# Graph attention layer with residual and layer norm: the stage ahead of the main loop rebuilt

## The diff under test

SyncE now loads x first, in four chunks of 3, 4, 4 and 5 tiles, and ScalarE's queue loads the weights `w_f` first of all. Each chunk of x has a scale of its own, and the scales are brought to one by `r_down` when `r` is cast. The float32 matmuls for `sl_wide` are gone: the left scores are picked from `s6` (now made after tile 6 of `r`), turned by one TensorE transpose, stored to DRAM and loaded back in all partitions by two broadcasting transfers. The masked relu becomes exponential first, then one VectorE operation (min with a cap, times adjacency), so the operation that makes `miss` is gone. Block 0's TensorE loop begins with the adjacency matmuls of eight inner tiles and keeps them eight ahead. The addition of 0.5 to `x_r` moves from ScalarE to GpSimd, behind the wait for the last adjacency transfer; `x_r` is issued after eight adjacency transfers have landed instead of four.

```diff
+CUT = (0, 3, 7, 11, 16)
+NC = len(CUT) - 1
-S6_AFTER = 3
+S6_AFTER = 6
+ROW_AFTER = 8
+EXP_AT = (14, 15)
+MASK_AT = (14, 15)
+LEAD = 8
...
         @block.sync
-            sp.dma_start(wsat[:], w_saT).then_inc(v_loaded, 16)
...
+            for c in range(NC):
+                sp.dma_start(x_t[:, :, cols(c)], xT[:, :, cols(c)]).then_inc(x_loaded[c], 16)
...
-            sp.wait_ge(adj_ready, NG)
+            sp.wait_ge(sl_in_rows, 1)
+            sp.dma_start(sl_dram, sl_rows[:]).then_inc(sl_stored, 16)
+            sp.wait_ge(sl_stored, 16)
+            for half, tiles in enumerate((slice(0, IT), slice(IT, JT))):
+                sp.dma_start(sl_wide[:, tiles.start * P:tiles.stop * P],
+                             sl_dram[tiles, :].rearrange("t p -> (t p)").partition_broadcast(P))\
+                  .then_inc(sl_ready[half], 16)
+            sp.wait_ge(adj_ready, 2 * NG)
             sp.dma_start(x_r[:], xrows).then_inc(rows_loaded, 16)
...
         @block.gpsimd
             top_of_x(0)
+            load_adj(0)
...
             pool.wait_ge(nsr_top_done, 1)
             nc.gpsimd.partition_all_reduce(shift[:], nsr_top[:], P, MAX).then_inc(shift_done, 1)
...
             for n in range(NB * NG - 3, NB * NG):
                 landed(n)
+            pool.wait_ge(rows_loaded, 16)
+            for g in range(NB):
+                rows = slice(g * IT, (g + 1) * IT)
+                nc.gpsimd.tensor_scalar(x_r[:, rows, :], x_r[:, rows, :], 0.5, None, ALU.add).then_inc(half_added, 1)
...
         @block.scalar
-            def exp_f(p, h, jt):
-                act.wait_ge(relu_done, 2 * p + h + 1)
-                nc.scalar.activation(f_32[:, jt % SF, :], f_32[:, jt % SF, :], ACT.Exp,
-                                     bias=expo_f[:, jt:jt + 1], scale=-(1.0 - LEAK)).then_inc(f32_done, 1)
+            def exp_f(b, jt):
+                nc.scalar.activation(f_32[:, jt % SF, :], sl_wide[:, bass.ds(b * IB, IB)], ACT.Exp,
+                                     bias=expo_b[:, jt:jt + 1], scale=-(1.0 - LEAK)).then_inc(exp_done, 1)
...
+            act.dma_start(w_f[:], w_rhs).then_inc(w_loaded, 16)
+            act.dma_start(wsat[:], w_saT).then_inc(v_loaded, 16)
...
+                if t == EXP_AT[0]:
+                    act.wait_ge(sl_ready[0], 16)
...
-                if p < IT + PRE:
-
-                    g = p - PRE
-                    act.wait_ge(rows_loaded, 16)
-                    nc.scalar.activation(x_r[:, g * IT:(g + 1) * IT, :], x_r[:, g * IT:(g + 1) * IT, :],
-                                         ACT.Copy, bias=0.5).then_inc(half_added, 1)
...
         @block.vector
-            def masked_relu(n, b, jt):
-                dve.wait_ge(miss_set, b * NG + jt // GJ + 1)
...
+            def masked_f(n, b, jt):
+                dve.wait_ge(exp_done, n + 1)
                 nc.vector.scalar_tensor_tensor(
...
+                    out=f_32[:, jt % SF, :], in0=f_32[:, jt % SF, :], scalar=cap[:, jt:jt + 1],
+                    in1=adj[:, bass.ds((b * JT + jt) * IB, IB)],
+                    op0=ALU.min, op1=ALU.mult).then_inc(f32_done, 1)
...
             def pair(p, b, jt):
 
-                relus(p, b, jt)
-                if not isinstance(p, int) or p >= PRE + 2:
+                if not isinstance(p, int) or p >= PRE:
                     low_part(p - 2, (jt - 4) % JT)
+                masks(p, b, jt)
...
-            dve.wait_ge(half_added, IT)
-            dve.wait_ge(sl_copied, NB)
+            dve.wait_ge(half_added, NB)
...
         @block.tensor
-            pe.wait_ge(vl_set, KT)
-            for c in range(NB):
-                pe.wait_ge(x_loaded[c], 16)
-                for k in range(KT):
-                    ins = nc.tensor.matmul(att[c][:], vl_wide[:, k, :], x_t[:, k, c * IB:(c + 1) * IB],
-                                           start=(k == 0), stop=(k == KT - 1))
-                ins.then_inc(sl_done, 1)
...
+                if t == ROW_AFTER:
+                    pe.wait_ge(ident_set, 2)
+                    pe.wait_ge(v_copied, 1)
+                    pe.wait_ge(sl_picked, 1)
+                    nc.tensor.transpose(gcn[0][0:JT, 0:P], sl_cols[:], ident[:]).then_inc(sl_turned, 1)
...
-            with pe.Fori(0, NB - 1) as b:
+            for jt in range(LEAD):
+                pe.wait_ge(rl_done, max(jt + 1, JT - IT))
+                if jt % GJ == 0:
+                    pe.wait_ge(adj_ready, jt // GJ + 1)
+                for it in range(IT):
+                    adj_part(0, jt, it)
+            for jt in range(JT):
+                pe.wait_ge(fh_done, jt // 2 + 1)
+                for it in range(IT):
+                    high_part(0, jt, it)
+                pe.wait_ge(fl_done, jt // 2 + 1)
+                for it in range(IT):
+                    ins = low_part(0, jt, it)
+                ins.then_inc(unit_used, 1)
+                ahead = jt + LEAD
+                if ahead < JT:
...
+                    for it in range(IT):
+                        adj_part(0, ahead, it)
+
+            with pe.Fori(1, NB - 1) as b:
                 for jt in range(JT):
                     unit(b, jt).then_inc(unit_used, 1)
```

More of the change, by code:

```diff
@@ L47 @@
 EPS_VAR = 1e-5
[L48 to L53 removed]
+CUT = (0, 3, 7, 11, 16)
[5 more added lines that the diff above has]
+LEAD = 8
+PRE = len(EXP_AT)
 TAIL = 7
@@ L83, in graph_layer @@
         acols = sb("acols", [P, KT, 2], F32)
[L84 to L87, removed]
+        ident = sb("ident", [P, P], F32)
+        sl_cols = sb("sl_cols", [P, JT], F32)
+        sl_rows = sb("sl_rows", [JT, P], F32)
+        peaks_x = sb("peaks_x", [P, NC], F32)
         peaks_w = sb("peaks_w", [P, 2], F32)
-        peak_w = sb("peak_w", [P, 2], F32)
-        top_x = sb("top_x", [P, 2], F32)
+        top_x = sb("top_x", [P, NC + 1], F32)
         top_w = sb("top_w", [P, 2], F32)
[L92 to L95, removed]
+        scale_x = sb("scale_x", [P, NC + 1], F32)
+        r_down = sb("r_down", [P, NC], F32)
         scale_w = sb("scale_w", [P, 2], F32)
@@ L106, in graph_layer @@
         shift = sb("shift", [P, 1], F32)
-        expo_f = sb("expo_f", [P, JT], F32)
+        expo_b = sb("expo_b", [P, JT], F32)
+        expo_c = sb("expo_c", [P, JT], F32)
+        cap = sb("cap", [P, JT], F32)
         expo_q = sb("expo_q", [P, 1], F32)
@@ L156, in graph_layer @@
         misc_loaded = sem("misc_loaded")
-        x_loaded = [sem(f"x_loaded{c}") for c in range(NB)]
-        peak_parts = sem("peak_parts")
+        x_loaded = [sem(f"x_loaded{c}") for c in range(NC)]
+        sl_stored = sem("sl_stored")
+        sl_ready = [sem(f"sl_ready{i}") for i in range(2)]
+        sl_picked = sem("sl_picked")
+        sl_turned = sem("sl_turned")
+        sl_in_rows = sem("sl_in_rows")
+        ident_set = sem("ident_set")
         rows_loaded = sem("rows_loaded")
@@ L223, in graph_layer, with chunk, cols @@
         r_banks = [*att, *gcn[2:]]
-        def chunk_scale(c):
-            return scale_x[:, min(c, 1):min(c, 1) + 1]
+        def chunk(t):
+            return sum(t >= cut for cut in CUT[1:-1])
+        def cols(c):
+            return slice(CUT[c] * P, CUT[c + 1] * P)
         def down(t):
-            return r_first[:] if t < IT else RDOWN
+            return r_down[:, chunk(t):chunk(t) + 1]
         def r_bank(t):
@@ L284, in landed, with top_of_x @@
                 pool.sem_inc(adj_ready, 1)
-            def top_of_x(g):
-                pool.wait_ge(peak_x_done, g + 1)
-                nc.gpsimd.partition_all_reduce(top_x[:, g:g + 1], peak_x[:, g:g + 1], P,
+            def top_of_x(c):
+                pool.wait_ge(peak_x_done, c + 1)
+                nc.gpsimd.partition_all_reduce(top_x[:, c:c + 1], peaks_x[:, c:c + 1], P,
                                                MAXABS).then_inc(top_x_done, 1)
+            nc.gpsimd.memset(ident[:], 1.0).then_inc(ident_set, 1)
+            pool.wait_ge(ident_set, 1)
+            nc.gpsimd.affine_select(ident[:], ident[:], [[-1, P]], ALU.is_equal, 0.0, base=0,
+                                    channel_multiplier=1).then_inc(ident_set, 1)
+            pool.wait_ge(peak_w_done, 1)
+            nc.gpsimd.partition_all_reduce(top_w[:, 0:1], peaks_w[:, 0:1], P, MAXABS).then_inc(top_w_done, 1)
             top_of_x(0)
-            pool.wait_ge(peak_w_done, 1)
-            nc.gpsimd.partition_all_reduce(top_w[:], peak_w[:], P, MAXABS).then_inc(top_w_done, 1)
+            load_adj(0)
             top_of_x(1)
-            load_adj(0)
+            pool.wait_ge(peak_6_done, 1)
+            nc.gpsimd.partition_all_reduce(top_w[:, 1:2], peaks_w[:, 1:2], P, MAXABS).then_inc(top_6_done, 1)
+            top_of_x(2)
+            top_of_x(3)
             load_adj(1)
@@ L361, in _ @@
                                      scale=scale_w[:, 0:1]).then_inc(wh_done, 1)
[L362 to L369, removed]
+            x_high(0)
+            act.wait_ge(v_done, 1)
+            nc.scalar.copy(w6[:, :, 4:6], gcn[0][:, 0:2 * KT].rearrange("p (k c) -> p k c", k=KT))\
```

(94 more changed lines are left out.)

132 lines of the change are left out of this document (43 added, 89 removed).

## The computation

```python
type_sum = adj @ x                                   # adj_a and adj_b are the same matrix
attn_a = sigmoid(concat([type_sum, x], 1) @ Wa.T + ba)
attn_b = sigmoid(concat([type_sum, x], 1) @ Wb.T + bb)
h = x @ W_sa
s_left, s_right = h @ a_sa[0, :256], h @ a_sa[0, 256:]
scores = s_left[:, None] + s_right[None, :]
e = where(adj != 0, exp(-leaky_relu(scores, 0.01)), 0)
attn = e / (sum(e, axis=1, keepdims=True) + 1e-5)
x_a = attn @ h
x_b = adj @ (x @ W_gcnb) + b_gcnb
y = x + sigmoid(attn_a * x_a + attn_b * x_b)
out = (y - mean(y)) / sqrt(var(y) + 1e-5)            # over the last axis
```

## Baseline

| | |
|---|---|
| time, median of 3 executions | 192.22 us (191.19 to 192.34) |
| profiled execution, first to last instruction (its own device time isn't listed) | 189.5 us |
| PE busy / DVE busy / ACT busy / POOL busy | 174.4 / 154.7 / 122.1 / 17.8 us |
| mean granted TensorE clock, share of full speed | 0.989 |
| chain of waits that ended last | PE 66%, DMA 18%, issue 5%, DVE 5% |
| adjacency transfers, median from issue to landing | 9.3 us |
| DMA share, 54 to 69.4 us / after it, to 76 us | 0.9 or more / below 0.6, then 0 |

### Its profile

The page is one execution under the profiler, slowest core; times in us unless marked ns, Lnnn a source line. Parts: engine busy times, 40 slices in busy tenths (PEclk is TensorE's granted clock), DMA queues, the critical chain, the costliest instruction groups (busy, mean ns, idle before and its releaser), DMA issues.

```text
span 189.5 us, 4092 instructions
## 1 busy us (share of the span) xinstructions
PE 174.4 (92%) x1464; PEld 140.8 (74%) x1464; DVE 154.7 (82%) x315; ACT 122.1 (64%) x209; POOL 17.8 (9%) x31
## 2 busy tenths in 40 slices
PE   1695999999899999999999999999999999999960
PEld 1441464468678888888888888888888888888850
DVE  0389999989288995499999939999996699987783
ACT  2135937942799881969459756981983879377231
POOL 0004014211221000000030000003000000030121
PEclk9999999999999999999999999999999999999995
DMA  4972908999999960000002000000020000002011
GB/s 117 237 284 33 189 3 161 214 344 301 214 214 213 216 129 0 0 0 0 0 2 111 0 0 0 0 0 0 24 86 0 3 2 0 3 0 111 3 55 57
DMA packets 5692, 15.76 MB, mean 83 GB/s; under 512 B 1200, under 2 KB 1840, under 8 KB 5552
## 3 DMA queue, kind: packets, MB, share of 16 engines
q0 software_dynamic: 2304, 8.39, 22.5%
q1 hardware_dynamic: 3376, 7.22, 11.0%
HBM read 21.90 MB, written 2.10 MB: 127 GB/s over the span
## 4 chain that ended last, share of the span: by engine, by line
PE 66%; DMA 18%; issue 5%; DVE 5%; ACT 2%; SPq 2%; POOL 1%; POOLq 0%
PE gcn L849 13%; PE gcn L851 13%; PE att L865 13%; PE att L859 13%; PE att L861 13%; DMA x_r<-in_xrows 7%; DMA adj<-in_adjT 6%; DMA w_f<-in_w 4%; SPq L257 1%; DVE f_lo L493 1%; DVE peaks_w L539 1%; ACT f L321 1%; DVE peaks_x L521 1%; ACT x_r L387 1%; DVE x_t L651 1%
## 5 line engine op out<-in xcount | busy, mean ns | idle before, releaser
L859 PE MATMUL att<-r_hi,f_hi 128*128 128x257 f16 x256 | 61.8, 273 | 0.9 <-ACT f_hi L328 0.9
L861 PE MATMUL att<-r_lo,f_hi 128*128 128x256 f16 x256 | 61.7, 272 | 0.0
L849 PE MATMUL gcn<-r_hi,adj 128*128 128x258 f16 x256 | 60.7, 273 | 0.0
L851 PE MATMUL gcn<-r_lo,adj 128*128 128x258 f16 x256 | 60.5, 272 | 0.0
L321 ACT ACTIVATE f<-f,expo_f 128x512 f32<-128x512 f32 x64 | 43.4, 717 | 24.0 <-DVE f L484 23.9
L484 DVE SCALAR_TENSOR_TENSOR f<-sl_wide,s,miss 128x512 f32<-128x512 f32 (+1 forms) x64 | 45.1, 746 | 0.9
L865 PE MATMUL att<-r_hi,f_lo 128*128 128x257 f16 x256 | 45.4, 273 | 0.2 <-DVE f_lo L493 0.2
L493 DVE TENSOR_TENSOR f_lo<-f,f_hi 128x1024 f16<-128x1024 f32 x32 | 38.9, 1219 | 5.5 <-ACT f_hi L328 5.2
L328 ACT CAST f_hi<-f 128x1024 f16<-128x1024 f32 x32 | 32.9, 1030 | 0.0
L859 PEld LDWEIGHTS att<-r_hi,f_hi 128*128 128x128 f16 x256 | 24.9, 97 | 4.4 <-ACT f_hi L328 1.2
L865 PEld LDWEIGHTS att<-r_hi,f_lo 128*128 128x128 f16 x256 | 24.8, 97 | 3.7 <-DVE f_lo L493 0.5
(11 more groups left out here) (106 smaller groups left out, 157.4 us busy)
## 6 DMA issues: line engine op xcount, KB each, us to landing
adj<-in_adjT POOLq DMA_DIRECT2D x16, 512.0 KB, 9.3
x_t<-in_xT SPq DMA_DIRECT2D x4, 512.0 KB, 7.5
x_r<-in_xrows SPq DMA_DIRECT2D x1, 2048.0 KB, 13.0
out_dram<-x_r SPq DMA_DIRECT2D x3, 512.0 KB, 2.6
w_f<-in_w SPq DMA_DIRECT2D x1, 512.0 KB, 8.5
out_dram<-x_r SPq DMA_DIRECT2D x4, 128.0 KB, 1.8
wsat<-in_w_saT SPq DMA_DIRECT2D x1, 256.0 KB, 2.6
bg<-in_b_row SPq DMA_DIRECT2D x1, 128.0 KB, 6.9
```

The lines of the kernel that those rows point to most:

```text
L849: nc.tensor.matmul(gcn[it][:, 0:GC], a, r_hi[:, jt, G0:RC], start=(jt == 0), stop=False, skip_group_check=True)
L851: return nc.tensor.matmul(gcn[it][:, 0:GC], a, r_lo[:, jt, G0:RC], start=False, stop=(jt == JT - 1), skip_group_check=True)
L859: nc.tensor.matmul(att[it][:, 0:HC], f, r_hi[:, jt, 0:HC], start=(jt == 0), stop=False, skip_group_check=True)
L861: nc.tensor.matmul(att[it][:, 0:D], f, r_lo[:, jt, 0:D], start=False, stop=False, skip_group_check=True)
```

## On the chip

Slower: a run takes 15.4% more time than it did.

The changed kernel takes 220.94 us (219.59 to 221.89); the kernel before took 191.7 us beside it. The ratio is 1.154, with a 95% interval of 1.147 to 1.161. The profiled span is 218.6 us instead of 189.5 us, 29.1 us more. The direction was as forecast; the size was not: 203.5 us was forecast, and 209 us as the upper bound.

What follows compares the result with a forecast made beforehand. TensorE was taken to bound the kernel; its 71 to 82 us wait, less 2.6 us of block 0 left, with 1 to 3 us given back, summed to about 11.5 us over 192.22 us: 203.5 us, range 198 to 209.

Steps and rivals of the forecast that it cites:

- The main cause: At block 0's tile 12, TensorE waits for VectorE's low parts, held up by GpSimd's four additions behind the last adjacency landing.
- The step that failed: Size of TensorE's stop in block 0: additions on GpSimd end near 81 us, so it waits from 71 to 82 us.
- the last landing: End of the adjacency stream: last transfer lands near 75.5 us, against near 69.4 us in the kernel before.
- four additions of 1.3 us each: On GpSimd behind the last adjacency landing: each addition estimated at 1.3 us, against 1.05 us on ScalarE; end near 81 us.
- The shift that starts the stream: Ahead of the adjacency stream: small columns come three tiles later, so shift and stream start about 3 us later.
- the scores' broadcasts: In the adjacency stream: 1 MB of broadcast scores costs 2.9 us, half of what the 2 MB of rows cost.
- the scores' trip is covered: At block 0's start: eight tiles of adjacency matmuls, about 7 us, cover the left scores' trip through DRAM.
- the earlier start of r is lost again: Ahead of block 0: r starts some 5 us earlier, but TensorE waits for VectorE; block 0 begins about 0.5 us earlier.

## Looking back

### Why the prediction was right in direction and wrong in size

**The main cause, forecast rightly.** The addition of 0.5 to the rows of x was moved from ScalarE to GpSimd, behind the last adjacency transfer, and VectorE waits for all four additions before the loop in which it still owes the low parts of block 0's tiles 12 to 15. TensorE stood still for 21.55 us at tile 12 for it. With VectorE's wait moved to the first residual the time fell from 220.9 to 198.9 us; with the additions back on ScalarE it was 198.2 us; and with nothing but these additions moved, the kernel before went from 190.5 to 215.9 us.

**The step that failed: its size.** The prediction had the last landing at 75.5 us, four additions of 1.3 us each, their end near 81 us, and a stop of TensorE of 11 us (71 to 82 us). The additions ended at 98.0 us, 17 us later, and TensorE restarted at 99.61 us instead of 82 us. That is the whole miss: from the restart to the end the forecast left 121.5 us (82 to 203.5 us), and the changed kernel took about as long (99.61 to 220.94 us). Three terms made it:

- Left out, 7.1 us: between GpSimd's change of configuration (a pair of instructions on its sequencer) at 79.8 us and the first addition at 87.0 us GpSimd does nothing that the profile shows. GpSimd had done all-reduces until then, and these are its first ordinary arithmetic operations since. A 128 x 1 operation put ahead of the last landings took the pair ahead with it and gave 6.5 us back (214.4 us); with these additions alone moved, in the kernel before, the gap was 7.5 us. The row on which this could have been seen is not in the page of before: that kernel has the same change ahead of its first power operation, at 71.0 us, where GpSimd then waits until 96.1 us anyway.
- Mis-sized, 5.8 us: an addition took 2.76 us on GpSimd, not 1.3 us. The estimate was set beside ScalarE's 1.05 us with nothing from GpSimd behind it. The only row of GpSimd's own arithmetic, 1.46 us for a power on 128 x 4, pointed at a slow engine.
- Mis-sized, 4.1 us: the last landing came at 79.56 us. The shift that starts the stream came 4.7 us later than before (forecast 3 us). From there to its last issue the stream took 4.1 us longer, where the forecast had 2.9 us for the scores' broadcasts. And the last transfer took 9.3 us from issue to landing, where the forecast had counted 7.9 us: it read the landing before as 69.4 us from the fall of the DMA share, though the issue at 61.48 us and the usual 9.3 us put it at 70.8 us.

The Trainium skill, "GPSIMD Engine Reference", section "2.1 Instruction dispatch", says that the first call to a freshly loaded kernel costs an unseen load of about 6 us behind the change of configuration. The traces agree in kind, with 7.1 to 7.5 us here. Its section "4.1 Engine selection" calls operations with one input on GpSimd roughly line-rate; here such an operation took 2.76 us for 1024 elements a partition, 2.6 times ScalarE's time, and the measurement decides.

**Forecast wrongly: the scores' trip is covered.** The prediction held that eight tiles of adjacency matmuls, 7 us, hide the left scores' trip through DRAM. They hid it until 48.4 us; the scores landed at 48.75 us, and TensorE waited 4.26 us for the first f and then ran 12 matmuls at half pace. In the changed kernel this cost nothing, by the order of the waits: the additions set the restart at 99.61 us, and TensorE would only have stood longer at tile 12 (argued, not run). With the stop gone it counts: in the kernel without the additions, holding the adjacency's fifth and later transfers back until the scores had landed cut the broadcast from 9.1 to 3.8 us and the time from 199.0 to 191.3 us. The prediction had counted what the scores do to the adjacency stream, and not what the stream does to the scores.

**Right in mechanism: the earlier start of r is lost again.** The work on r starts 3.9 us earlier (14.68 us; forecast 5 us), but casting r waits for the scales of all of x and VectorE gives its first low part of r at 25.93 us, 2.4 us later than before (forecast about as late), so six banks fill and TensorE waits 2.49 us. Block 0 began at 41.41 us, against 40.4 us forecast and 40.91 us before.

**Left out: the clock.** Behind the waits of 4.26 and 21.55 us TensorE ran at half pace, 3.0 us in all; the granted clock read 0.57 from 52 to 56 us and 0.58 from 100 to 104 us. Only the second stretch, 1.8 us, lies behind the restart.

With the additions gone, the adjacency held back for the scores, and three small edits ahead of the main loop (a peak and the small products moved, the identity matrix loaded), the rebuilt stage takes 188.5 us, a ratio of 0.990 (0.984 to 0.995) to the kernel before. So the rebuilding is worth about 1% by itself, part of which comes from dropping the additions (0.8 us in the kernel before); two waits hid it under 30 us.

### What to carry to other kernels

When work moves to an engine that is idle on average, look at what it queues behind there and who waits for it: the four additions were 4 us on ScalarE and stopped TensorE for 21.6 us on GpSimd. Put a wait where the value is first read, since moving one wait to the seventh of the eight steps of VectorE's loop gave 22 us back. Don't let a small transfer that the main path waits for share the DMA engines with a stream that can wait: 256 KB took 9.1 us beside 2 MB of adjacency and 3.8 us without.

### What the runs showed that was not expected

- GpSimd's change between all-reduces and ordinary arithmetic took 7.1 us (the changed kernel), 7.5 us (additions alone moved) and 7.4 us (tiny operation ahead). Not every change costs this: the same pair at 1.2 us, between the two operations that make the identity matrix, was followed by the second of them within 0.1 us. It acted at the head too: with those two operations ahead, the first all-reduce ran at 10.5 us though its input was ready at 5.8 us, and in other runs of that order at 10.1 to 11.6 us; without them it ran at 8.72 us, 8.0 us behind the pair, and the time fell from 189.6 to 188.5 us.
- Removing matmuls slowed others. The kernel before ran float32 matmuls from 7.48 to 16.47 us, and r's matmuls of 512 columns came every 0.22 us. Without them r's first eight came every 0.43 us, 1.2 columns per ns, the lower of TensorE's two levels (1.2 and 2.4 GHz), though the granted clock's row reads 1.00 there. Eight float32 matmuls on the weights put ahead brought 0.22 us back.
- The granted clock read 0.57 in the window (52 to 56 us) with the end of the wait of 4.3 us, and 0.50 in the window behind the wait of 1.9 us and the short matmuls that followed it. Around the changed kernel's wait of 2.49 us (24 to 28 us) it read 1.00.
